# Eleven and fourteen steps between a second-layer head's scores and its turned scores and products, and minima rows sent by ScalarE's queue

## The chip, the cores and the metric

The kernel runs on all eight cores of one Trainium2 chip. Each core computes four of the 32 sequences, and the first sequence once more (its keys decide a mask that all share). The time is device microseconds of the slowest core. Runs of the kernel before: 623.99, 622.42 and 623.98 us, median 623.98.

## The reference, cut to what matters

Two decoder layers stand behind each other, each with 16 heads of 16 features on 256 tokens of 256 features.

```
# layer 1
x1 = LN(x);  x = x + softmax(q k^T / 4 + mask) v  Wo + bo          # attention kind 0
x = x + ctx Wg + bg
x = x + relu(LN(x) W1 + b1) W2 + b2                                 # "ffn0"
# layer 2
x1 = LN(x);  s = q k^T / 16;  blocks off by a router and causal     # attention kind 1
x = x + softmax(s) v  sa_out + b
x = x + softmax(cross attention of LN(x) on ctx) ca_out + b         # attention kind 2
x = x + relu(LN(x) W1 + b1) W2 + b2                                 # "ffn1"
```

Products are made of halves: a float32 operand is split into a high and a low part, and three matmuls (high by high, high by low, low by high) give one product. q and k are split into three bf16 parts, which are stacked on 96 partitions, so that one matmul gives a head's scores.

## The kernel before

**Slots.** The program is one stream of 13 attentions of 16 heads, 208 heads in all, in the order of `ATTENTIONS`: kind 0 for the sequences 0 to 4 (heads 0 to 79), then kind 1 and kind 2 of the four own sequences, mixed (heads 80 to 207; these are "direct" heads). Slot s is the step in which head s has its scores made. Every engine walks the same slots, from -10 to `LAST_SLOT`, and does in each the steps of the heads whose lag falls on it (`LAGS`), and the pieces of the schedule that stand there (`schedule`, `PIECES`): norms, turns, q and k (`q0`+`qk0` for the first 8 heads, `q1`+`qk1` for the last 8), `v`, the output product (`tro`, `out`), and the feed-forward parts (`up`, `down`). TensorE's order in a slot is scores, pieces, turn, products (`TENSOR_ORDER`).

**A direct head.** Slot j: TensorE makes the scores in `SC`, VectorE takes the minimum of each row (L832, or L838 with the mask). After four heads GpSimd splits the minima into three bf16 rows (L647 to L653, lag 1), TensorE turns them (L1142, lag 2), VectorE copies them to `min_rows` (L860, lag 3), and SyncE's queue sends them into rows 96 to 98 of `QS` (L530). Then, at the lag of "turn", TensorE makes the scores a second time, the other way round and with the minimum taken off, in `PT` (L1127, L1128). ScalarE takes the exponential twice, once rounded to `PH` (L705) and once whole to `PR` (L708); VectorE (L882) or GpSimd (L663) takes `PL` = `PR` - `PH`, by `LOW_ON_POOL`, which a planner fills from tables of work. TensorE multiplies `PH` and `PL` by `V` (L1160, "products"); sums and outputs close a group of four.

**Rings.** `PT` has 2 buffers, `PH` and `PL` have 3, `PR` 3. The exponentials of head j wait until the products of head j-3 are made (`av_done`), and the turn of head j until the exponentials of head j-2 are. `QS` and `KS` have 3 buffers of 8 heads ("halves"): half h is stacked from `parts` by 12 DMAs on SyncE's queue (L515, L516), after GpSimd has made the low part of q and k (L606), and after the last head of half h-3 has been turned. The scores of the first head of a half wait for all 12.

**SyncE's queue** holds a plan sorted by slot: loads, the stacks, the minima rows, the stores. GpSimd does in a slot the minima's split and the outputs, then the pieces, and the low halves of heads last. ScalarE does the exponentials first and then the pieces; it sends the weights at the start (L675) and no other DMA.

**Offsets.** Below, "offset n" is the slot n after the first of an attention, so slot 120 is offset 8 of the attention of heads 112 to 127. Direct builds of q and k stand at offset 8 of the attention before theirs (`qk0`).

Of the kernel before, what the change touches and what calls it, by code (L numbers as in the profile page):

```python
# [15 lines left out]
P = 128  # L16
# [3 lines left out]
H, HD = 16, 16  # L20
HH = H // 2
# [11 lines left out]
ROWS = len(QSLOTS) * HD  # L33
# [34 lines left out]
GROUP = 4  # L68
LAGS = dict(scores=(0, 0), minimum=(0, 0), exps=(1, 9), turn=(2, 8), high=(3, None), low=(3, 9), products=(4, 10),
            sums=(5, 11), outputs=(5, 11), min_split=(None, 1), min_turn=(None, 2), min_copy=(None, 3))  # L70
NG = H // GROUP
# [20 lines left out]
def heads_at(step, slot):  # L92

    return [j for j in range(HEADS) if lag(step, j) is not None and j + lag(step, j) == slot]


def batches_at(step, slot):

    return [j // GROUP for j in heads_at(step, slot) if j % GROUP == GROUP - 1]

FFN_OF = {"ffn0": 0, "ffn1": 1}
# [6 lines left out]

BUILD_SHIFT = [8, 0, 0, 2, 0, 0, 0, 6, 6, 6, 6, 6, 6]
AFTER_SHIFT = [0, 0, 0, 0, 0, 6, 6, 6, 6, 6, 6, 6, 6]  # L110

# [22 lines left out]
def schedule():  # L134
# [12 lines left out]
    for g, (a, b) in enumerate(ATTENTIONS):  # L147
        start, end = H * g, after(a, b)
        n = (0, 2, 3)[a]
        first = start - H + o["build"] + BUILD_SHIFT[g]  # L150
        if a == 1:
# [5 lines left out]
        if a == 2:  # L157
            add(first, "build2", b, (o["tr"] - 1, "trc"))
        add(first, f"build{a}", b, (0, f"stats{n}"), (o["norm"], f"norm{n}"), (o["tr"], f"tr{n}"), (o["q0"], "q0"),
            (o["qk0"], "qk0"), (o["v"], "v"), (o["q1"], "q1"), (o["qk1"], "qk1"), (o["qk1"] + 1, f"row{n}"))  # L160
        turned_at = first + o["qk1"] + 1
        if a == 0:
# [105 lines left out]
def program(nc, x, ctx_in, mask, weights, small, rows, rw1, out):  # L268
    with ExitStack() as stack:
# [8 lines left out]
        def sem(name):  # L278
            if name not in made:
                made[name] = stack.enter_context(nc.semaphore(name))  # L280
            return made[name]
# [84 lines left out]
        def min_known(j):  # L366

            return sem(f"rows_in{j // GROUP % 2}"), 16 * ((j // GROUP - FIRST_DIRECT // GROUP) // 2 + 1)
# [97 lines left out]
        def stream(first_steps, last_steps, piece):  # L466

            for slot in range(FIRST_SLOT, LAST_SLOT + 1):
                for name, step in first_steps:
                    for j in heads_at(name, slot):  # L470
                        step(j)
                for name, stage_name, b in pieces_at(slot):
                    piece(name, stage_name, b)
                for name, step in last_steps:
                    for j in heads_at(name, slot):
                        step(j)
# [5 lines left out]
        def _(sp):  # L482
# [40 lines left out]

            def put_min(i):

                n = i - FIRST_DIRECT // GROUP
                sp.wait_ge(sem("min_copied"), n + 1)
                half = i * GROUP // HH
                r, h8 = half % 3, i * GROUP % HH
                sp.dma_start(QS[r][ROWS:STACK, h8:h8 + GROUP, :].rearrange("p h (t q) -> p (h t) q", q=P),  # L530
                             min_rows[:, :]).then_inc(sem(f"rows_in{i % 2}"), 16)

            def store(b):
# [12 lines left out]
            for slot, name, k, b in PIECES:  # L546
                if name in ("qk0", "qk1"):
                    g, c = AT[int(k[5]), b], int(name[2])
                    at = stack_slot(slot, g, c)
                    plan += [(at + n, stack_pairs, (g, c, 2 * n)) for n in range(3)]  # L550
            plan += [(slot, put_min, (i,)) for slot in range(FIRST_SLOT, LAST_SLOT + 1) for i in batches_at("min_copy", slot)]
            plan += [(slot + 1, store, (b,)) for slot, name, k, b in PIECES if name == "down3" and k == "ffn1"]
# [117 lines left out]
        def _(act):  # L670
# [28 lines left out]
            def exps(j):  # L699
# [14 lines left out]
                ins.then_inc(sem("exp_done"), 1)  # L714

            def piece(name, k, b):
                if name == "unit":
# [55 lines left out]
            for n in range(AHEAD):  # L773
                load_unit(n)
            stream([("high", high), ("exps", exps)], [], piece)

# [568 lines left out]
```

## Time and profile before

| | us |
|---|---|
| median of 3 runs | 623.98 |
| profiled execution | 627.74 |
| its span (core 1, the slowest; the others 612.0 to 620.4) | 625.9 |
| heads 96 to 207 from first scores to last, core 1 | 271.5 |
| from the last head's scores to the end | 55.7 |

Busy shares of the span: TensorE 77%, VectorE 70%, ScalarE 56%, GpSimd 49%. The views to read are the list of waits, the busy time in stretches that follow the attentions, and the timeline of one engine around a wait.

### The profile page before, as it was taken

The numbers are of one execution on the slowest core, as the hardware profiler recorded it, in microseconds if no ns is written. First come the engines' busy times: TensorE is split into PE (matmuls) and PEld (weight loads), VectorE is DVE, ScalarE is ACT, GpSimd is POOL, SyncE is SP. The second block draws the span as 40 slices with busy tenths as digits, with TensorE's granted clock in tenths as the row PEclk, the third lists the DMA queues.
The fourth block names the chain that finished last, engine by engine and source line by source line (L and its number), as shares of the span: only waits on it lengthen the run. The fifth ranks groups of instructions, "written<-read, shape, count | busy, mean of one in ns | idle before, by whom it ended". The sixth has DMA issues, their size and how long they took to land.

```text
span 625.9 us, 13212 instructions; the slowest of 8 cores (612.0 to 625.9 us)
## 1 busy us (share of the span) xinstructions
PE 484.2 (77%) x4569; PEld 432.4 (69%) x4569; DVE 440.3 (70%) x1281; ACT 353.1 (56%) x761; POOL 305.6 (49%) x453
## 2 busy tenths in 40 slices
PE   3759977996977997988876678667689677777857
PEld 3659866996976887887765566546578456565847
DVE  6869989688878888776567577575767665666332
ACT  2437876784765776735545444553465563575703
POOL 2433315335323542455748566574766665576610
PEclk9957579898889898998988686876898867797968
DMA  7698903201302213010213021220300302100000
GB/s 201 124 170 163 185 27 82 73 14 52 91 0 52 70 27 85 10 52 2 53 36 86 3 69 36 69 53 22 82 19 23 107 11 52 52 2 19 2 17 18
DMA packets 56866, 36.09 MB, mean 58 GB/s; under 512 B 6880, under 2 KB 52960, under 8 KB 56800
## 3 DMA queue, kind: packets, MB, share of 16 engines
q1 hardware_dynamic: 52624, 27.64, 17.9%
q10 hardware_dynamic: 4176, 7.60, 5.5%
q8 instruction: 37, 0.61, 0.4%
q14 instruction: 29, 0.24, 0.1%
HBM read 13.53 MB, written 1.05 MB: 23 GB/s over the span
## 4 chain that ended last, share of the span: by engine, by line
PE 43%; DVE 18%; POOL 11%; issue 9%; SPq 8%; ACT 5%; DMA 5%; DVEq 0%; POOLq 0%; ACTq 0%; PEldq 0%
PE T L1066 8%; PE T L1068 7%; PE T L1067 7%; PE SC L1097 4%; SPq L515 4%; PE PT L1108 4%; PE AV L1160 4%; PE T L1184 4%; SPq L516 4%; DVE xhat L909 4%; POOL PL L663 3%; DVE PL L882 3%; DMA QS<-min_rows 2%; DVE PR L847 2%; PE PT L1128 2%
## 5 line engine op out<-in xcount | busy, mean ns | idle before, releaser
L1160 PE MATMUL AV<-V,PH 128*128 128x49 bf16 x768 | 76.3, 197 | 53.8 <-POOL PL L663 47.5
L1160 PEld LDWEIGHTS AV<-V,PH 128*128 128x128 f16 x768 | 61.8, 104 | 66.4 <-POOL PL L663 52.0
L705 ACT ACTIVATE PH<-PT 128x512 f16<-128x512 f32 (+1 forms) x128 | 69.6, 544 | 65.2 <-PE PT L1128 64.6
L1097 PE MATMUL SC<-KS,QS 96*128 96x256 bf16 (+1 forms) x416 | 89.2, 302 | 8.0 <-DMA KS<-parts 8.0
L663 POOL TENSOR_TENSOR PL<-PR,PH 128x384 f16<-128x384 f32 (+1 forms) x77 | 81.1, 1059 | 12.3 <-ACT PR L708 12.2
L1066 PE MATMUL T<-XH,WH 128*128 128x256 f32 x232 | 78.6, 339 | 3.2 <-DVE XL L915 1.5
L1160 PE MATMUL AV<-V,PL 128*128 128x49 bf16 x768 | 74.1, 194 | 0.0
L713 ACT ACTIVATE PR<-PR,nmax 128x256 f32<-128x256 f32 x160 | 72.2, 503 | 2.2 <-DVE nmax L847 1.9
L1067 PE MATMUL T<-XL,WH 128*128 128x256 f32 x232 | 71.4, 308 | 0.0
L1068 PE MATMUL T<-XH,WL 128*128 128x256 f32 x232 | 70.8, 305 | 0.0
L847 DVE CUSTOM_DVE_ANT_0 PR<-SC,mask_add 128x256 f32<-128x256 f32 x160 | 60.7, 416 | 13.9 <-PE SC L1097 13.6
L708 ACT ACTIVATE PR<-PT 128x512 f32<-128x512 f32 (+1 forms) x128 | 70.0, 547 | 0.0
L620 POOL TENSOR_TENSOR hl<-hf,hh 128x512 fp32r<-128x512 f32 x32 | 41.1, 1285 | 57.2 <-ACT hh L763 57.2
L1128 PE MATMUL PT<-QS,KS 99*128 99x256 bf16 (+1 forms) x256 | 59.5, 302 | 8.5 <-DMA QS<-min_rows 7.9
L725 ACT ACTIVATE XH<-T 128x512 fp32r<-128x512 f32 x36 | 21.5, 598 | 70.4 <-PE T L1184 70.4
L1108 PE MATMUL PT<-ident,PR 128*128 128x128 f32 x320 | 58.0, 312 | 3.1 <-DVE PL L882 2.5
L604 POOL CAST parts<-rest 128x512 bf16<-128x512 f32 x26 | 16.7, 643 | 88.6 <-DVE rest L944 88.6
L882 DVE TENSOR_TENSOR PL<-PT,PH 128x512 f16<-128x512 f32 x80 | 54.8, 686 | 5.6 <-ACT PH L696 5.5
L1160 PEld LDWEIGHTS AV<-V,PL 128*128 128x128 f16 x768 | 56.9, 105 | 2.6
L832 DVE TENSOR_REDUCE nmin<-SC 128x2 f32<-128x512 f32 x64 | 43.3, 681 | 21.7 <-PE SC L1097 21.6
L696 ACT ACTIVATE PH<-PT 128x512 f16<-128x512 f32 x80 | 47.3, 592 | 19.8 <-PE PT L1108 19.3
L882 DVE TENSOR_TENSOR PL<-PR,PH 128x512 f16<-128x512 f32 (+1 forms) x51 | 43.9, 861 | 17.0 <-ACT PR L708 17.0
(151 smaller groups left out, 1459.9 us busy)
## 6 DMA issues: line engine op xcount, KB each, us to landing
QS<-parts SPq DMA_DIRECT2D x156, 64.0 KB, 2.8
KS<-parts SPq DMA_DIRECT2D x156, 64.0 KB, 2.7
X<-weights ACTq DMA_DIRECT2D x17, 256.0 KB, 5.1
ctx_tok<-ctx_in SPq DMA_DIRECT2D x9, 256.0 KB, 3.4
spare<-weights ACTq DMA_DIRECT2D x6, 256.0 KB, 4.7
hf<-weights ACTq DMA_DIRECT2D x6, 256.0 KB, 4.4
X<-x SPq DMA_DIRECT2D x5, 256.0 KB, 5.3
mask_add<-mask SPq DMA_DIRECT2D x5, 256.0 KB, 2.7
```

What stands on the lines that cost most here:

```text
L663: pool.tensor_tensor(PL[j % RING_T][:, at, :], turned_probs(j), PH[j % RING_T][:, at, :], ALU.subtract).then_inc(sem("p_low_pool"), 1)
L708: act.activation(turned_probs(j), PT[j % 2][:, at, :], ACT.Exp, scale=-1.0).then_inc(sem("exp_done"), 1)
L713: ins = act.activation(probs, probs, ACT.Exp, bias=nmax[:, j % RING_P, qt:qt + 1], scale=-1.0)
L847: ins = dve.tensor_tensor_reduce(out=PR[:, j % RING_P, qt, :], in0=SC[j % 2][:, qt, :], in1=mask_add[b % 2][:, qt, :], scale=1.0, scalar=3 ...
L882: dve.tensor_tensor(PL[j % RING_T][:, at, :], source, PH[j % RING_T][:, at, :], ALU.subtract).then_inc(sem("p_low"), 1)
L1066: pe.matmul(out, sh, mh, start=first, stop=False, skip_group_check=not lone)
L1067: pe.matmul(out, sh, ml, start=False, stop=False, skip_group_check=not lone)
L1068: return pe.matmul(out, sl, mh, start=False, stop=last, skip_group_check=not lone)
L1097: ins = pe.matmul(SC[j % 2][:, qt, 0:n], QS[r][0:ROWS, h8, qt * P:(qt + 1) * P], KS[r][0:ROWS, h8, 0:n], start=True, stop=True)
L1108: ins = pe.transpose(PT[j % 2][:, block_of(0, kc, qt), :], PR[:, j % RING_P, qt, kc * P:(kc + 1) * P], ident[:, :])
L1128: ins = pe.matmul(into, KS[r][:, h8, kc * P:(kc + 1) * P], QS[r][:, h8, q0:S], start=a != 1, stop=True)
L1160: ins = pe.matmul(AV[:, qt * GROUP + h % GROUP, :], half[j % RING_T][:, block_of(a, kc, qt), :], V[g % 2][:, kc, h, :], start=(kc == 0 and ...
```

## The change

Three things are changed.

1. Lags of direct heads: turn 8 to 11, exponentials and low halves 9 to 12, products 10 to 14, sums and outputs 11 to 15. The kind 0 lags stay. Between a head's turn and its products stand three slots, not two. The kernel has 4 slots more at its end.
2. The minima rows are sent by ScalarE's queue, as the last step of the slot in which VectorE copies them, no longer by SyncE's.
3. Pieces move with the lags. All that follows a direct attention starts 4 slots later (`AFTER_SHIFT` 6 to 10). Of a direct build, `q1` and `qk1` now stand together at offset 12 (`qk1` was at 13), and `v` at offset 15 (was 10). The first two direct builds also start 6 slots later. `LOW_ON_POOL` comes out with 73 heads, not 77.

```diff
-LAGS = dict(scores=(0, 0), minimum=(0, 0), exps=(1, 9), turn=(2, 8), high=(3, None), low=(3, 9), products=(4, 10),
-            sums=(5, 11), outputs=(5, 11), min_split=(None, 1), min_turn=(None, 2), min_copy=(None, 3))
+LAGS = dict(scores=(0, 0), minimum=(0, 0), exps=(1, 12), turn=(2, 11), high=(3, None), low=(3, 12), products=(4, 14),
+            sums=(5, 15), outputs=(5, 15), min_split=(None, 1), min_turn=(None, 2), min_copy=(None, 3))
...
-BUILD_SHIFT = [8, 0, 0, 2, 0, 0, 0, 6, 6, 6, 6, 6, 6]
-AFTER_SHIFT = [0, 0, 0, 0, 0, 6, 6, 6, 6, 6, 6, 6, 6]
+LATE_BUILD = dict(build=4, norm=1, tr=2, q0=4, qk0=4, q1=8, qk1=8, v=11)
+
+BUILD_SHIFT = [8, 0, 0, 2, 0, 0, 0, 0, 0, 0, 0, 0, 0]
+AFTER_SHIFT = [0, 0, 0, 0, 0, 10, 10, 10, 10, 10, 10, 10, 10]
...
-        first = start - H + o["build"] + BUILD_SHIFT[g]
+        late = {**o, **LATE_BUILD} if a else o
+        first = start - H + late["build"] + BUILD_SHIFT[g]
...
-            (o["qk0"], "qk0"), (o["v"], "v"), (o["q1"], "q1"), (o["qk1"], "qk1"), (o["qk1"] + 1, f"row{n}"))
-        turned_at = first + o["qk1"] + 1
+            (o["qk0"], "qk0"), (late["v"], "v"), (late["q1"], "q1"), (late["qk1"], "qk1"), (late["qk1"] + 1, f"row{n}"))
+        turned_at = first + max(late["qk1"], late["v"]) + 1
...
+            def put_min(j):
+
+                if j % GROUP != GROUP - 1:
+                    return
+                n = (j - FIRST_DIRECT) // GROUP
+                act.wait_ge(sem("min_copied"), n + 1)
+                r, h8 = j // HH % 3, j % HH - GROUP + 1
+                act.dma_start(QS[r][ROWS:STACK, h8:h8 + GROUP, :].rearrange("p h (t q) -> p (h t) q", q=P),
+                              min_rows[:, :]).then_inc(min_known(j)[0], 16)
...
-            stream([("high", high), ("exps", exps)], [], piece)
+            stream([("high", high), ("exps", exps)], [("min_copy", put_min)], piece)
```

TensorE, before, in slot 121 (after the scores of head 121). `PT1` takes head 113; the number of `PH` is that of the head modulo 3.

```order
L1127 MATMUL PT1<-mask_turned,ident_b 128x256
L1128 MATMUL PT1<-QS2,KS2 128x256
L1127 MATMUL PT1<-mask_turned,ident_b 128x128
L1128 MATMUL PT1<-QS2,KS2 128x128
L1142 MATMUL AV<-ident_b,min_parts1 24x128
L1160 MATMUL AV<-V0,PH0 128x49
L1160 MATMUL AV<-V0,PL0 128x49
```

The same slot in the changed kernel:

```order
L1126 MATMUL PT0<-mask_turned,ident_b 128x256
L1127 MATMUL PT0<-QS1,KS1 128x256
L1126 MATMUL PT0<-mask_turned,ident_b 128x128
L1127 MATMUL PT0<-QS1,KS1 128x128
L1141 MATMUL AV<-ident_b,min_parts1 24x128
L1159 MATMUL AV<-V0,PH2 128x49
L1159 MATMUL AV<-V0,PL2 128x49
```

Before, head 113 is turned and head 111 is multiplied by V; now heads 110 and 107 are.

GpSimd, before, from the middle part of q and k in slot 120 on (`parts0` is the first half, `V0` the values):

```order
L604 CAST parts0<-rest0 128x512
L606 TENSOR_TENSOR parts0<-rest0,parts0 128x512
L663 TENSOR_TENSOR PL0<-PR,PH0 128x384
L632 TENSOR_TENSOR o_tok<-osum,orec 128x2x64
L613 CAST V0<-rest1 128x32x16
L615 TENSOR_TENSOR V0<-rest1,V0 128x32x16
L663 TENSOR_TENSOR PL0<-PR,PH0 128x384
```

In the changed kernel, from the same piece on, up to the second half's:

```order
L593 CAST parts0<-rest0 128x512
L595 TENSOR_TENSOR parts0<-rest0,parts0 128x512
L652 TENSOR_TENSOR PL0<-PR,PH0 128x384
L621 TENSOR_TENSOR o_tok<-osum,orec 128x2x64
L652 TENSOR_TENSOR PL2<-PR,PH2 128x384
L652 TENSOR_TENSOR PL0<-PR,PH0 128x384
```

The values no longer stand between the two halves of q and k. The first low half behind `parts0` is head 111's before and head 108's now.

SyncE's queue, before, while the half of heads 112 to 119 is stacked:

```order
L515 DMA QS2<-parts0 16x8x256
L516 DMA KS2<-parts0 16x8x256
L530 DMA QS0<-min_rows 3x8x128
L515 DMA QS2<-parts0 16x8x256
L516 DMA KS2<-parts0 16x8x256
```

ScalarE in the changed kernel, around slot 122:

```order
L694 ACTIVATE PH2<-PT0 128x384
L697 ACTIVATE PR<-PT0 128x384
L712 DMA QS2<-min_rows 3x8x128
L694 ACTIVATE PH0<-PT1 128x384
L697 ACTIVATE PR<-PT1 128x384
```

The DMA of the minima has left the middle of the stack and stands between the exponentials of two heads.

## Rows read from the trace of the kernel before

**Rows 1.** The page's first line.
```profile
span 625.9 us, 13212 instructions; the slowest of 8 cores (612.0 to 625.9 us)
```

**Rows 2.** Waits, whole run: engine line <- waited for: us in total, times, longest.
```profile
PE AV L1160 <- POOL PL L663: 47.5, 29, 4.5
...
PE PT L1128 <- DMA QS<-min_rows: 7.9, 4, 3.1
...
PE PT L1127 <- DMA QS<-min_rows: 6.8, 6, 2.1
```

**Rows 3.** Stretches: from:to, length, busy us of each engine, granted clock, DMA.
```profile
338.70:375.10 36.40, 26.45 (x263) 21.98 (x262) 24.03 (x96) 17.41 (x40) 22.55 (x41) 0.76 0.17 45
...
410.20:452.10 41.90, 26.66 (x266) 21.56 (x262) 27.80 (x104) 20.22 (x43) 26.54 (x44) 0.73 0.21 54
...
494.10:537.30 43.20, 27.91 (x264) 21.58 (x261) 28.84 (x56) 20.51 (x41) 27.65 (x45) 0.74 0.18 47
...
570.20:625.90 55.70, 39.29 (x334) 35.51 (x329) 20.74 (x37) 23.53 (x47) 18.44 (x22) 0.82 0.03 11
```

**Rows 4.** Timeline of TensorE: start, us, operation, [idle before <- releaser].
```profile
323.29 0.20 PE L1160 MATMUL AV<-V,PH 128*128 128x49 bf16 x1 [3.71 <-POOL PL L663]
...
360.10 0.20 PE L1160 MATMUL AV<-V,PH 128*128 128x49 bf16 x1 [3.71 <-POOL PL L663]
...
374.81 0.22 PE L1160 MATMUL AV<-V,PH 128*128 128x49 bf16 x1 [3.04 <-POOL PL L663]
...
397.26 0.18 PE L1160 MATMUL AV<-V,PH 128*128 128x49 bf16 x1 [1.63 <-POOL PL L663]
...
518.07 0.23 PE L1160 MATMUL AV<-V,PH 128*128 128x49 bf16 x1 [4.22 <-POOL PL L663]
```

**Rows 5.** Timeline of GpSimd, slot 120.
```profile
359.14 0.90 POOL L663 TENSOR_TENSOR PL<-PR,PH 128x384 f16<-128x384 f32 x1
```

**Rows 6.** Timeline of TensorE: first scores of slots 112, 113, 127, 128, 130, 136.
```profile
338.75 0.33 PE L1097 MATMUL SC<-KS,QS 96*128 96x128 bf16 x2
...
339.40 0.33 PE L1097 MATMUL SC<-KS,QS 96*128 96x128 bf16 x2
...
371.11 0.33 PE L1097 MATMUL SC<-KS,QS 96*128 96x128 bf16 x2
...
375.06 0.60 PE L1097 MATMUL SC<-KS,QS 96*128 96x256 bf16 x2
...
378.02 0.42 PE L1097 MATMUL SC<-KS,QS 96*128 96x256 bf16 x2
...
388.62 0.60 PE L1097 MATMUL SC<-KS,QS 96*128 96x256 bf16 x2
```

**Rows 7.** SyncE's queue: stacks of heads 128 to 143, and one minima row.
```profile
359.20 0.61 SPq L515 DMA_DIRECT2D QS<-parts  x1
...
364.25 0.74 SPq L530 DMA_DIRECT2D QS<-min_rows  x1
...
372.02 0.56 SPq L515 DMA_DIRECT2D QS<-parts  x1
...
378.88 0.58 SPq L516 DMA_DIRECT2D KS<-parts  x1
```

**Rows 8.** One line's instructions: of L515 the landing, of the minima rows the issue.
```profile
DMA to landing us min/median/max: 2.6/2.8/7.2
...
L530 SPq DMA_DIRECT2D QS<-min_rows x32: 698/747/862, 279.5 to 579.1; - x32
```

**Rows 9.** Timeline of TensorE, two of the twelve matmuls of a piece.
```profile
354.70 0.28 PE L1066 MATMUL T<-CH,WH 128*128 128x256 f32 x1
354.82 0.28 PE L1067 MATMUL T<-CL,WH 128*128 128x256 f32 x1
```

**Rows 10.** Timelines of VectorE and ScalarE, slot 126.
```profile
370.53 0.20 DVE L860 COPY min_rows<-AV 24x128 bf16<-24x128 bf16 x1
...
371.15 0.49 ACT L705 ACTIVATE PH<-PT 128x384 f16<-128x384 f32 x1 [1.29 <-PE PT L1128]
```

More of the change, by code:

```diff
@@ L94, in heads_at @@
     return [j for j in range(HEADS) if lag(step, j) is not None and j + lag(step, j) == slot]
-def batches_at(step, slot):
-    return [j // GROUP for j in heads_at(step, slot) if j % GROUP == GROUP - 1]
 FFN_OF = {"ffn0": 0, "ffn1": 1}
@@ L522, in stack_slot @@
                 return max(slot + 1, last + lag("turn", last) if half >= 0 and direct(last) else slot)
[L524 to L531, printed above, removed]
             def store(b):
@@ L550, in _ @@
                     plan += [(at + n, stack_pairs, (g, c, 2 * n)) for n in range(3)]
-            plan += [(slot, put_min, (i,)) for slot in range(FIRST_SLOT, LAST_SLOT + 1) for i in batches_at("min_copy", slot)]
             plan += [(slot + 1, store, (b,)) for slot, name, k, b in PIECES if name == "down3" and k == "ffn1"]
```

## The prediction

> **What bounds the kernel now.** I read the list of waits first. TensorE walks the slots in order, so whatever stops it stops the stream. Two of its waits belong to this change: the products wait for GpSimd's low half, 47.5 us in 29 places, and the turns wait for the minima rows, 7.9 + 6.8 = 14.7 us in 10 places [rows 2]. Then the stretches that follow the attentions [rows 3]: in the three of about 36 to 43 us that are shown from the middle of the second layer, no engine is busy for more than about three quarters, and TensorE's granted clock is 0.73 to 0.76, so it goes at the lower level, 1.2 GHz, for about half of the time. The second layer is bound by latency, not by any engine's work: that speaks for more distance between the steps. Last, the timeline around one of the waits. In slot 120 q and k of the next attention are made, GpSimd has to wait for VectorE's rest of them, makes their parts until 359.1, and only then takes the low half of head 111 (0.90 us) [rows 5]; TensorE stands for 3.71 us before that head's products, in slot 121, until 360.10 [rows 4].
>
> How fast a slot can be is seen from the scores of slots 112 and 113, 0.65 us apart at the full clock, and of slots 128 and 130, 2.96 us for two, at the lower one [rows 6]. So a slot without a piece is worth 0.65 to 1.5 us on TensorE; I take 1.2, since ScalarE's two exponentials alone come near 1 us (0.49 us for one of kind 1 [rows 10]).
>
> **The lags: the waits for GpSimd.** Products come three slots behind the turn, not two. Of the waits of 47.5 us, five stand behind the parts of `qk0`: from 3.71 at 323.29 to 4.22 at 518.07, with 1.63 as the smallest [rows 4], 17.2 in all (3.71, 3.71, 1.63, 3.90, 4.22). In the changed order GpSimd still takes a low half right behind these parts in four of them, and its products come one slot later than they do now: each wait is shorter by 1.2 us. In the fifth the first low half stands one slot later again, and I keep 1.4. That leaves about 12 us. A second kind stands behind `qk1` and the row (3.04 at 374.81 [rows 4]; 19 us in the whole run with those that follow). There the first low half on GpSimd is now that of two slots later, and its products four slots behind the piece: these go. Of the small rest, 11 us, I keep 4. So 47.5 becomes 12 + 4 = 16, **-31 us**. Bounds: the extra slot may be worth only 0.65 (then 14.5 stay of the first kind), and the whole 11 of the rest may stay: -22. At best only 6 us stay: -41.
>
> **The minima rows.** They have to land before the turn, 5 slots after the copy, not 2. The longest chain now is queue plus landing: the row of 364.25 went out behind 8 DMAs of the stack [rows 7], and one takes 0.75 us to issue [rows 8]. Three slots more are at least 2 us, and the queue behind which they waited is gone: all 14.7 us go, **-14.7**.
>
> **What ScalarE pays.** 32 issues of 0.75 us are 24 us [rows 8], on an engine that is busy for about half of each stretch [rows 3]. It also waits there for VectorE's copy; with it are held the exponentials of the next head, and behind them the low half and the products. The copy of slot 126 begins at 370.53 and lasts 0.20, and ScalarE could not have gone on before 371.15 in any case, as it waited for the turn [rows 10]. The issue then ends about 0.3 us late. With a slot more behind the exponentials this mostly hides. Bounds 0 to 24 us; I take **+1**. If the cover is gone, it is a rival, below.
> The Trainium skill (DMA: Bandwidth & Descriptors, "Issuing engines are not separate DMA queues") says that issuing from several engines saves only the sequencer's time to issue, usually small beside the transfer. By that rule the move would be worth nothing in itself. The row here shows twelve issues in 372.02 to 379.5, 7.4 us, against a landing of 2.8 [rows 7, 8], so on this queue the issue is the larger part; the sum above needs neither.
>
> **The new wait: the stacks.** Half h of `QS` and `KS` may only be filled when the last head of half h-3 is turned, and that comes three slots later. From the turn in slot 127 (after 371.11) to the scores of slot 136 at 388.62 there are 17.1 us now [rows 6]. The stack takes 372.02 to 378.88 to issue, 0.6 for the last, and lands 2.8 us after its start, at 381.7 [rows 7, 8]: 10.2 us from the turn, margin 6.9. In the changed kernel the turn is in slot 130. Out of the window go slots 127 to 129 (371.5 to 378.02, 6.5 us [rows 6]) and most of slot 130 (0.9), and the minima wait in it (0.9): 17.1 - 8.3 = 8.8 us, against 10.2 needed. TensorE waits some 1.5 us at this clock and up to 4.5 us at the full clock. I take 2.2. This holds for the second halves of four attentions (scores of slots 120, 136, 152 and 184), 9 us; in the others feed-forward pieces fill the window. For first halves the queue starts at the end of the parts, 359.20 for slot 128 [rows 7], and 9.8 us later the stack has landed, as no minima row stands in it any more. TensorE would be at slot 128 after five slots, two of them with a piece of twelve matmuls (0.12 us each at the full clock [rows 9]) behind the end of the wait for head 108: 8 to 12 us. A wait of 0 to 2, 1 us for each of six: 6 us. Together **+15**; bounds 5 and 26.
>
> **The pieces and the ends.** The builds of the first two direct attentions are put on slots that are already full: q, k and the output share slots 72 and 88. In the first layer four pieces of twelve matmuls, 1.4 us each [rows 9], lose their cover at worst: 0 to 5.8 us, I take **+2.5**. At the end four slots are added. The stretch of 55.7 us behind the last scores [rows 3] takes in four heads more, 0.65 to 1.5 us each [rows 6], and the same work leaves the slots 84 to 94, where the lag opens: 0 to +4, I take **+2**. Nothing in the last feed-forward part changes.
>
> **Sum.** -31 - 14.7 + 1 + 15 + 2.5 + 2 = -25.2 us. On the profiled execution's 627.74 us (span 625.9 [rows 1], 1.8 around it) that is 602.5, a factor of 0.960. On the median of 623.98 it is **599 us**.
>
> **The rivals.**
> *The clock comes back as well.* The pauses that go are those after which TensorE runs at the lower level (0.73 to 0.76 granted [rows 3]). Were it at 0.9 in the four stretches of this kind, the 26.5 us of busy TensorE in each [rows 3] would take 26.5 x 0.74/0.9 = 21.8, 19 us less in all, of which the stacks then hold back some 7: 12 us more. That gives 587. For it: every long pause shrinks. Against it: a pause at each half takes their place.
> The Trainium skill (TensorE: Matmul & The Clock Gate, "HAM oscillation — how this bites in real kernels") describes matmul streams that swing between the two levels because they wait for others, and by it the loss is larger than the wait itself; the granted clocks of these stretches agree.
> *The stacks bind.* The cycle "turn of the old half, twelve DMAs, scores of the new one" takes over: 2.5 us at each of 13 halves, 32 us instead of 15, for which the half-used margins of today speak. 616 us.
> *The slot is none.* The exponentials of head j have to wait for the products of head j-3, which now stand in the slot just before; so the third slot may only lengthen the wait for the ring, and the 47.5 us stay, at other places. Then -14.7 + 15 + 5.5 = +6, less what moves off `qk1`: 624 us, no change. Against it: the exponentials (1 us) and the low half (0.9 us [rows 5]) fit into the three slots with 1 us to spare.
> *ScalarE is held (slower).* At each of 32 minima rows it stands until the copy and issues for 0.75 us; if copies come a slot late, because VectorE does them behind its sums and its pieces, 1.4 us for each are lost to the exponentials and, with a ring of three, to the products: 32 x 1.35 = 43 us in place of 1. -25 + 42 = +17: 641 us. It becomes slower as soon as each costs over 0.8 us. Against it: the copy of slot 126 was there before ScalarE could go on [rows 10].
>
> **How the numbers follow.** Forecast 0.52 (own range 591 to 608), clock 0.12, stacks 0.22, no slot 0.06, ScalarE 0.08. A change of 0.3% (1.9 us) is about what a measurement of this kernel can tell. Faster 0.86, the same 0.06, slower 0.08. The range of 8 in 10 goes from 586, which takes in the clock's case in part, to 616, with most of the stacks' case.
>
> **What would show it.** In the profile after: the products' wait for GpSimd near 16 us, with what is left right behind `parts` at offset 8; no wait of a turn for the minima rows; a new wait of the scores for `KS<-parts`, 1 to 3 us at most halves; ScalarE's DMA just before its next exponential; the stretches of 36 to 43 us down to 31 to 35; the end longer by 2 to 7 us. Wrong I am if TensorE's waits for GpSimd or ScalarE sum to over 35 us, or if the scores' new wait is over 30.

## The result and the profile after

The changed kernel takes 618.85 us (median of five runs, 616.9 to 619.85) against 623.98 us before (five runs). The ratio is 0.990, with a 95% interval of 0.986 to 0.994: faster by 5 us, 1.0%, not by 25, and above the range's upper end of 616. The profiled execution took 618.85 us, its span is 617.0 us on core 3.

The page's first line and its busy times:

```profile
span 617.0 us, 13208 instructions; the slowest of 8 cores (605.8 to 617.0 us)
...
PE 476.3 (77%) x4569; PEld 430.4 (70%) x4569; DVE 434.1 (70%) x1285; ACT 354.1 (57%) x761; POOL 307.1 (50%) x449
```

The waits of the changed kernel, TensorE's alone (who waited, for whom, us in total, times, longest):

```profile
PE T L1183 <- DVE xhat L908: 50.7, 21, 4.5
PE AV L1141 <- POOL min_parts L642: 20.6, 15, 3.1
PE AV L1159 <- POOL PL L652: 12.0, 5, 3.2
PE AV L1159 <- DVE min_rows L859: 9.3, 7, 1.7
PE SC L1096 <- DMA KS<-parts: 6.8, 6, 3.0
```

The same view of the kernel before, for those of them that [rows 2] does not hold:

```profile
PE T L1184 <- DVE xhat L909: 33.8, 20, 3.7
...
PE SC L1097 <- DMA KS<-parts: 8.0, 1, 8.0
```

There the wait for the split of the minima (L1142 <- L653) is 1.9 us and that for the copy of the rows (L1160 <- L860) 1.1 us.

What was aimed at went: the products' wait for GpSimd fell from 47.5 to 12.0 us, the turns' wait for the minima rows from 14.7 us to nothing. What came is in no line of the prediction's sum: 16.9 us more for `xhat`, the normed input that TensorE turns; 18.7 more for the split of the minima; 8.2 more for their copy. Together that is 43.8 of the 50.2 us.

The span is 8.9 us shorter. TensorE's idle time, span less busy, is 141.7 us before and 140.7 after. So nearly all of the 8.9 us between these two cores are in busy time: the same 4569 matmuls took 7.9 us less, at a mean granted clock of 0.862 instead of 0.839. The mean of all eight cores says it more sharply: the span fell by 4.4 us (617.3 to 613.0), busy time by 8.4 (477.2 to 468.8), and idle time rose by 4.0 (140.2 to 144.2). In the stretches that answer to [rows 3] (after: slots 112 to 127, 144 to 159, 176 to 191, and from the last scores to the end):

```profile
334.70:370.00 35.30, 24.90 (x264) 21.54 (x262) 23.73 (x97) 17.62 (x41) 22.40 (x40) 0.81 0.18 47
...
403.40:440.80 37.40, 25.60 (x263) 21.48 (x264) 24.97 (x98) 19.53 (x41) 24.65 (x40) 0.77 0.20 56
...
482.50:520.60 38.10, 26.39 (x264) 21.52 (x261) 24.62 (x48) 20.74 (x41) 25.85 (x40) 0.76 0.19 51
...
554.90:617.00 62.10, 45.04 (x397) 41.40 (x393) 22.92 (x42) 27.10 (x54) 23.38 (x28) 0.84 0.04 14
```

They went from 36.4, 41.9 and 43.2 us to 35.3, 37.4 and 38.1, where 31 to 35 were expected. The last one grew from 55.7 to 62.1. Heads 96 to 207 take 253.1 us, not 271.5 (253.0 and 267.1 in the mean of eight cores; some 30 of 2010 matmuls are no longer in that stretch). What was won there is again busy time, 15.5 of the 18.4 us; idle time fell by 2.9. Much of it was paid back outside: the slots 80 to 95 take 2.2 us more (40.8 against 38.6) and the end 6.4 more. The slots 0 to 79 take 3.9 us more between these two cores, but 0.8 in the mean of eight.

**Where the new waits sit.** The timeline of GpSimd around slot 112 of the changed kernel, whose scores are made at 334.74:

```profile
335.91 0.64 POOL L602 CAST V<-rest 128x512 bf16<-128x512 f32 x1 [0.54 <-DVE rest L935]
336.62 1.15 POOL L604 TENSOR_TENSOR V<-rest,V 128x512 bf16<-128x512 f32 x1
337.72 0.52 POOL L636 CAST min_parts<-nmin 128x8 bf16<-128x8 f32 x1
...
338.86 0.20 POOL L642 TENSOR_TENSOR min_parts<-min_rest,min_parts 128x8 bf16<-128x8 f32 x1
```

and waits of TensorE in the timeline of the same kernel: for the split, for `xhat` (with VectorE's statistics ahead of it), for a stack, and behind `parts`:

```profile
339.11 0.23 PE L1141 MATMUL AV<-ident_b,min_parts 128*24 128x128 bf16 x1 [2.62 <-POOL min_parts L642]
...
344.00 0.74 DVE L892 BATCH_NORM_STATS2 bn<-X 128x6 f32<-128x256 f32 x2
...
347.54 0.66 PE L1183 MATMUL T<-ident,xhat 128*128 128x128 f32 x4 [1.89 <-DVE xhat L908]
...
351.34 0.50 PE L1096 MATMUL SC<-KS,QS 96*128 96x128 bf16 x2 [1.43 <-DMA KS<-parts]
...
359.38 0.20 PE L1159 MATMUL AV<-V,PH 128*128 128x49 bf16 x1 [2.52 <-POOL PL L652]
```

The values `V` now stand at offset 15, one slot ahead of a split of the minima (offset 16, the next attention's 0). GpSimd goes in order: it waits for the rest of `V`, works 1.8 us on it, and only then splits; TensorE wants the split one slot later and stands 2.62 us. This comes at every attention from head 112 on (2.62, 2.51, 3.09, 2.51, 2.32 and 1.15 us in slots 113, 129, 145, 161, 177, 193), 14.2 of the 20.6 us. The wait for `xhat` shown here is the chain of a build's norm: statistics on VectorE at 344.00, the root on GpSimd, `xhat`, and TensorE's turn of it at 347.54, two slots behind the statistics. The chain takes 3.5 us, with TensorE waiting 1.89 of them. The same place in the timeline of the kernel before:

```profile
344.67 0.74 DVE L893 BATCH_NORM_STATS2 bn<-X 128x6 f32<-128x256 f32 x2
...
349.80 1.12 PE L1184 MATMUL T<-ident,xhat 128*128 128x128 f32 x4 [0.52 <-DVE xhat L909]
```

There 5.1 us lay between the two, and TensorE waited 0.52 us: the chain got shorter too, but by less than the slots over which it lies. The six such builds from head 96 on wait 9.9 us where they waited 5.0. The larger part of the rise is at the norms of three feed-forward parts, whose turns wait 3.47, 4.10 and 4.54 us where they waited 0, 0 and 0.79. One of them in the timelines of TensorE, before and after:

```profile
536.99 0.22 PE L1160 MATMUL AV<-V,PH 128*128 128x49 bf16 x1 [4.37 <-POOL PL L663]
...
531.93 0.66 PE L1183 MATMUL T<-ident,xhat 128*128 128x128 f32 x4 [4.10 <-DVE xhat L908]
```

Before, TensorE stood 4.37 us for GpSimd's low half just ahead of the turn, and when it came to this turn at 537.7, `xhat` had been ready since 537.1, 4.7 us after its statistics began (4.6 in the changed kernel). In the changed kernel the wait for the low half is gone, and nearly all of its length is spent on `xhat` instead. The stacks hold the scores of a second half by 1.43 us only, since the slots ahead of them hold other waits.

### The profile page after: what moved, and what is told of

The parts are those of the page before. It is cut to its first block, busy times and chain, and to the rows that moved or that the text cites. A ratio compares the mean times of both kernels' runs of the same rounds, so it can differ in the third digit from the quotient of the medians.

```text
span 617.0 us, 13208 instructions; the slowest of 8 cores (605.8 to 617.0 us)
## 1 busy us (share of the span) xinstructions
PE 476.3 (77%) x4569; PEld 430.4 (70%) x4569; DVE 434.1 (70%) x1285; ACT 354.1 (57%) x761; POOL 307.1 (50%) x449
## 4 chain that ended last, share of the span: by engine, by line
PE 45%; DVE 20%; POOL 12%; issue 8%; ACT 6%; SPq 4%; DMA 4%; ACTq 0%; DVEq 0%; POOLq 0%; PEldq 0%
PE T L1065 9%; PE T L1067 9%; PE T L1066 9%; PE PT L1107 4%; PE SC L1096 4%; PE AV L1159 4%; DVE xhat L908 3%; SPq L514 2%; PE T L1183 2%; DVE PL L881 2%; DVE PR L846 2%; PE T L1045 2%; DMA spare<-weights 2%; POOL hl L609 2%; SPq L515 2%
## 5 line engine op out<-in xcount | busy, mean ns | idle before, releaser
L1159 PE MATMUL AV<-V,PH 128*128 128x49 bf16 x768 | 74.2, 194 | 24.2 <-POOL PL L652 12.0
L1096 PE MATMUL SC<-KS,QS 96*128 96x256 bf16 (+1 forms) x416 | 85.5, 291 | 8.5 <-DMA KS<-parts 6.8
L652 POOL TENSOR_TENSOR PL<-PR,PH 128x512 f16<-128x512 f32 (+1 forms) x73 | 77.5, 1067 | 15.3 <-ACT PR L697 15.2
L1065 PE MATMUL T<-XH,WH 128*128 128x256 f32 x232 | 80.9, 349 | 3.3 <-DVE XL L914 2.3
L1066 PE MATMUL T<-XL,WH 128*128 128x256 f32 x232 | 74.2, 320 | 0.0
L1067 PE MATMUL T<-XH,WL 128*128 128x256 f32 x232 | 73.8, 318 | 0.0
L1183 PE MATMUL T<-ident,xhat 128*128 128x128 f32 x92 | 20.1, 357 | 50.7 <-DVE xhat L908 50.7
L1065 PEld LDWEIGHTS T<-XH,WH 128*128 128x128 f32 x232 | 54.1, 233 | 6.8 <-DVE XL L914 3.4
L1127 PE MATMUL PT<-QS,KS 99*128 99x256 bf16 (+1 forms) x256 | 56.8, 290 | 1.7 <-ACT PR L697 1.4
L724 ACT ACTIVATE XH<-T 128x512 fp32r<-128x512 f32 x36 | 21.5, 596 | 61.9 <-PE T L1183 61.8
L881 DVE TENSOR_TENSOR PL<-PR,PH 128x384 f16<-128x384 f32 (+1 forms) x55 | 43.2, 786 | 18.4 <-ACT PR L697 18.2
```

Of the source, the lines that this page charges most:

```text
L652: pool.tensor_tensor(PL[j % RING_T][:, at, :], turned_probs(j), PH[j % RING_T][:, at, :], ALU.subtract).then_inc(sem("p_low_pool"), 1)
L881: dve.tensor_tensor(PL[j % RING_T][:, at, :], source, PH[j % RING_T][:, at, :], ALU.subtract).then_inc(sem("p_low"), 1)
L1065: pe.matmul(out, sh, mh, start=first, stop=False, skip_group_check=not lone)
L1066: pe.matmul(out, sh, ml, start=False, stop=False, skip_group_check=not lone)
L1067: return pe.matmul(out, sl, mh, start=False, stop=last, skip_group_check=not lone)
L1096: ins = pe.matmul(SC[j % 2][:, qt, 0:n], QS[r][0:ROWS, h8, qt * P:(qt + 1) * P], KS[r][0:ROWS, h8, 0:n], start=True, stop=True)
```

## The experiments

Each was timed beside the kernel before on the same chip, whose medians there were 624.1 to 625.3 us. Four chips were used: one for e1, e3, e4 and e6, one for e5, e7, e8 and e10, one for e11 and e12, one for e13. Between chips the ratios are the safer comparison. The changed kernel's own ratio is 0.990 (0.986 to 0.994), from its comparison above.

### e1: the values two slots later

```diff
-LATE_BUILD = dict(build=4, norm=1, tr=2, q0=4, qk0=4, q1=8, qk1=8, v=11)
+LATE_BUILD = dict(build=4, norm=1, tr=2, q0=4, qk0=4, q1=8, qk1=8, v=13)
```

> The changed kernel with v of a direct build two slots later (offset 17 in place of 15). In the changed kernel TensorE waits 20.6 us for GpSimd's split of the minima (MATMUL AV<-ident_b,min_parts), mostly at offset 1, one slot behind v. Theory A (v on GpSimd stands right ahead of the split at offset 16 and makes it late): the waits at offset 1 go, the total falls from 20.6 to under 10 us, and the time falls by 5 to 10 us against the changed kernel (618.9), to 609 to 614. Theory B (the split is late because GpSimd is simply loaded, wherever v stands): the wait stays within 4 us of 20.6 or comes back as a wait for PL, and the time stays within 2 us.

Measured: 607.56 us, ratio 0.971 (0.964 to 0.977). The wait for the split fell to 6.7 us, in the list of waits of e1:

```profile
PE AV L1159 <- POOL PL L652: 15.5, 11, 3.0
...
PE AV L1141 <- POOL min_parts L642: 6.7, 7, 1.4
```

and in GpSimd's timeline of e1 the split is made ahead of `V`:

```profile
333.46 0.19 POOL L636 CAST min_parts<-nmin 128x8 bf16<-128x8 f32 x1
...
336.79 0.64 POOL L602 CAST V<-rest 128x512 bf16<-128x512 f32 x1 [1.44 <-DVE rest L935]
```

The time fell by 11.3 us against the changed kernel (12 by the two ratios), where 5 to 10 were expected. So one number in one table is worth more than the whole change. With `V` in the better place the kernel is 17.7 us faster than the kernel before on the same chip (625.28); the bad place gave some 11 or 12 of them back. In the mean of eight cores it is idle time that went, 144.2 to 132.8 us. `xhat` stayed at 50.2 us.

### e3: the minima rows back on SyncE's queue, all else changed

```diff
-            stream([("high", high), ("exps", exps)], [("min_copy", put_min)], piece)
+            stream([("high", high), ("exps", exps)], [], piece)
...
+            plan += [(slot, put_min, (i,)) for slot in range(FIRST_SLOT, LAST_SLOT + 1) for i in batches_at("min_copy", slot)]
```

> The changed kernel with the minima rows back on SyncE's queue, at their place in its plan (part 2 of the change undone alone). Theory A (the three slots alone make the rows land in time, the queue adds little): no wait of a turn for the rows, time within 2 us of the changed kernel. Theory B (SyncE's queue, which now waits longer for the turn of the old half, would hold the rows back behind the stacks): the turns wait 10 us or more for QS<-min_rows, and the stacks land about 1 us later, time 8 to 20 us above the changed kernel, that is near or over the kernel before.

Measured: 621.55 us, 0.996 (0.992 to 0.999), 2.7 us above the changed kernel, a little over the 2 us of theory A. No turn waits for the rows either way: with five slots from copy to turn, the lag alone does it. Scores wait 13.8 us for the stacks instead of 6.8, but 4.3 of these 7.0 us stand before the kernel's first scores (7.3 us against 3.0), where there are no rows yet. In the second layer it is 6.5 us against 3.8, where the rows stand among the stack's DMAs again. Given the lags, ScalarE's queue is worth about 3 us, with intervals that overlap, and what ScalarE pays for it doesn't show.

### e4: two slots between turn and products

```diff
-LAGS = dict(scores=(0, 0), minimum=(0, 0), exps=(1, 12), turn=(2, 11), high=(3, None), low=(3, 12), products=(4, 14),
+LAGS = dict(scores=(0, 0), minimum=(0, 0), exps=(1, 13), turn=(2, 12), high=(3, None), low=(3, 13), products=(4, 14),
```

> The changed kernel with turn, exponentials and low halves of direct heads one slot later (12, 13, 13), products still at 14: two slots between a turn and its products, as before, everything else as changed. Theory A (the third slot is what took the products' waits for GpSimd away): the wait AV<-V,PL for GpSimd rises from 12 us to 20 to 35 us, and the time by 8 to 20 us. Theory B (the waits went because qk1, v and the choice of low halves were moved, the third slot does nothing as the ring of three holds the exponentials anyway): the wait stays under 15 us and the time rises by less than 4 us, by the stacks that start a slot later.

Measured: 646.01 us, 1.034 (1.027 to 1.042), 27 us above the changed kernel.

Its waits of TensorE:

```profile
PE AV L1159 <- POOL PL L652: 38.4, 29, 3.6
```

The third slot is real: without it the products' wait for GpSimd is back at 38.4 us, above the 20 to 35 expected, and the time lost (8 to 20 us expected) about as much as that wait grew by, 26.4 us. The edit also moves the turn one slot later, which frees the buffers of the stacks a slot later; in the second layer the scores wait 9.7 us for them instead of 3.8, so not all of the 27 us is the products'. TensorE's idle time is 158.1 us, 17.4 more than in the changed kernel; its busy time is 10.1 more for the same matmuls.

### e7: the minima rows alone, in the kernel before

The kernel before, with `put_min` in ScalarE's stream as in the change's diff and nothing else.

> The kernel before with part 2 of the change alone: minima rows by ScalarE's queue, lags and pieces as before. Theory A (the rows were late in the kernel before because they stood behind the stacks in SyncE's queue): the turns' wait for QS<-min_rows falls from 14.7 us to under 5 us and the time by 5 to 12 us against the kernel before. Theory B (they are late because the copy and the landing alone fill the two slots): the wait stays over 10 us, and ScalarE's issues add 0 to 5 us. The sum in the prediction put ScalarE's own cost at 1 us; over 5 us here would show it mis-sized.

Measured: 615.68 us, 0.988 (0.984 to 0.991), 8.4 us below the kernel before.

Its waits of TensorE:

```profile
PE AV L1160 <- POOL PL L653: 50.4, 33, 4.9
PE T L1184 <- DVE xhat L909: 37.3, 20, 3.9
...
PE PT L1127 <- DMA QS<-min_rows: 3.5, 3, 1.4
```

So the second part of the change alone gives all that the change gives. The intervals of the two overlap: the new lags and the moved pieces together are worth nothing that this shows, although they take 38.4 us off the products' wait (50.4 to 12.0).

The Trainium skill (DMA: Bandwidth & Descriptors, "Issuing engines are not separate DMA queues") says that starting transfers from several engines saves only the issuing time, usually small beside the transfer. For one DMA the trace agrees: in the changed kernel too a stack DMA takes 0.58 us to issue and lands 2.8 us after its start. But twelve in one queue take 7 us to issue, and a row that stands behind them waits for that; here the time to issue is what the move saves, and it isn't small.

### e5 and e6: the statistics one slot earlier

```diff
-LATE_BUILD = dict(build=4, norm=1, tr=2, q0=4, qk0=4, q1=8, qk1=8, v=11)
+LATE_BUILD = dict(build=3, norm=2, tr=3, q0=5, qk0=5, q1=9, qk1=9, v=12)
```

with these numbers used for `norm`, `tr`, `q0` and `qk0` of a late build; e6 has v=14 and is to be read against e1.

> The changed kernel with the statistics of the direct builds and the context's turn one slot earlier, v where the change has it (offset 15). Theory A (length of the chain statistics, root, xhat): xhat's wait falls by 10 to 15 us from 50.7 as in the run with v late, and the time by 3 us or more against the changed kernel. Theory B (the stack of the second half, released by the turn at offset 2, is the next bound at offset 8): the wait for KS<-parts rises by 5 to 10 us, and the time stays within 2 us of the changed kernel.

> The changed kernel with v two slots later (offset 17) and, in the direct builds, the statistics one slot earlier (offset 3) and the context's turn one slot earlier, norm and turn where they were. In the changed kernel the turns of the normed input wait 50.7 us for VectorE's xhat, 33.8 before. Theory A (the chain statistics, GpSimd's root, xhat has a fixed length of some 3 us and the slots in front of the turn have become shorter than that): the waits at offset 6 (1.5 to 2.4 us each, seven builds) fall by half or more, xhat in all to 36 to 44 us, and the time by 4 to 8 us more than with v alone. Theory B (the stacks take over as soon as TensorE is faster there, since the second half's scores at offset 8 have no margin left): xhat's wait falls, the wait of the scores for KS<-parts rises by the same, and the time is that of v alone within 2 us.

Measured: e5 615.77 us, 0.989 (0.983 to 0.994); e6 610.80 us, 0.977 (0.971 to 0.983). TensorE's waits for `xhat` and those that rose, in e5:

```profile
PE T L1183 <- DVE xhat L908: 35.0, 14, 4.5
...
PE AV L1141 <- POOL min_parts L642: 31.3, 19, 2.7
...
PE SC L1096 <- DMA KS<-parts: 13.6, 6, 5.5
```

and in e6:

```profile
PE T L1183 <- DVE xhat L908: 35.6, 14, 4.5
...
PE SC L1096 <- DMA KS<-parts: 20.8, 10, 8.4
...
PE AV L1141 <- POOL min_parts L642: 14.3, 11, 2.4
```

Of the wait for `KS<-parts`, 5.5 us in e5 and 8.4 in e6 stand before the kernel's first scores, as 3.0 do in the changed kernel and 8.1 in e1. In both, 15 us of `xhat` wait go, all those at a build's turn in the second layer among them, and about as much comes back: in e5 10.7 at the split and 4.3 at the stacks of the second layer, in e6 against e1 7.6 and 9.1. e5's ratio can't be told from the changed kernel's, e6 comes out 3.2 us above e1, its interval overlapping. So the wait for `xhat` at the builds is no loss that this edit can take away by itself: when it goes, TensorE stands somewhere else. The long waits at the feed-forward norms (4.10 and 4.54 us) stay in both, and no run moved those.

### e8: the work behind an attention one slot earlier

e1, with `AFTER_SHIFT` 9 in place of 10.

> The changed kernel with v at offset 17 and everything that follows an attention one slot earlier (AFTER_SHIFT 9, not 10), which also makes the kernel one slot shorter. Theory A (each of the four slots added at the end costs 1 to 1.6 us): the time behind the last head's scores is 1 to 1.6 us shorter than with v late, and the time falls by about as much. Theory B (the turn of the output now stands right behind the outputs, and waits for them): TensorE waits for o_tok in eight places, and the time stays or rises.

Measured: 614.16 us, 0.986 (0.980 to 0.993), 6.6 us above e1. The end from the last scores to the last product is 28.6 us against 29.5, but products wait 15.1 us for the sums (`osum`) instead of 6.3, and 17.8 for GpSimd instead of 15.5, and the turn of the output waits 6.8 us for `o_tok` in six places, the sign of theory B. The longer end isn't cured by pulling what follows.

### e10: e1 with GpSimd's low halves ahead of its pieces

```diff
-            stream([("min_split", min_split), ("outputs", outputs)], [("low", low_half)], piece)
+            stream([("min_split", min_split), ("outputs", outputs), ("low", low_half)], [], piece)
```

The first list is what an engine does in a slot ahead of the pieces, the second what it does behind them.

> The changed kernel with v at offset 17 and GpSimd's low halves ahead of its pieces in a slot, not behind them. Theory A (what is left of the products' wait for PL comes from the low half that stands behind the parts at offset 8): that wait falls from 15.5 us to under 5 us, the parts end at most 1 us later, and the time falls by 2 to 8 us against the run with v late (607.6). Theory B (the stack of the first half, which starts at the end of the parts, bounds the stretch, and the products' wait only hides it): the products' wait goes but the scores at offset 0 wait for KS<-parts by as much, and the time stays within 2 us or rises.

Measured: 604.94 us, 0.973 (0.967 to 0.980). The products' wait for GpSimd fell from e1's 15.5 to 3.7 us, and the scores' wait for the stacks rose by 4.9 (11.3 to 16.2), with 2.9 more for the copy of the rows; the time can't be told from e1's. With the long lags that wait no longer sets the time by an amount that these runs can tell.

### e13, e7 and e11: the order and the rows, alone and together

e13 is the kernel before with the line of e10 and nothing else; e11 has that line and the rows sent by ScalarE. Lags and pieces are those of before in both.

> The kernel before with GpSimd's low halves ahead of its pieces, and nothing else. With the rows sent by ScalarE the same edit gave 23 us (615.7 to 592.7). Theory A (the two causes are independent): the wait for PL falls to 20 to 30 us, the minima rows' wait stays at 10 us or more, and the time is 18 to 25 us under the kernel before, about 603. Theory B (they cover each other: with TensorE earlier, the rows, still on SyncE's queue, are the next to be late): the rows' wait rises to 20 us or more, and the gain is under 15 us.

> The kernel before with the minima rows on ScalarE's queue and GpSimd's low halves ahead of its pieces in a slot; lags and pieces as before. Theory A (the products waited for the order of GpSimd's work, not for a lack of distance): the wait for PL falls from 50.7 us to under 20 us with two slots between turn and products, and the time falls by 10 us or more below the run with the rows alone (615.7), to 600 or less. Theory B (the distance is needed: the low half is ready too late even at the head of its slot, and the parts of q and k, now behind it, start their stacks later): the wait for PL stays over 30 us or turns into one for KS<-parts, and the time stays within 4 us of 615.7.

| in the kernel before | rows by SyncE | rows by ScalarE |
|---|---|---|
| low halves behind the pieces | 1 | 0.988 (0.984 to 0.991), e7 |
| low halves ahead of the pieces | 0.998 (0.995 to 1.000), e13 | 0.948 (0.944 to 0.953), e11 |

In us against the kernel before on the same chip: the order alone -1.3, the rows alone -8.4, both -32.2 (592.72). The waits of e13 say why one alone brings so little:

```profile
PE T L1184 <- DVE xhat L909: 40.6, 20, 3.7
PE PT L1127 <- DMA QS<-min_rows: 23.0, 7, 6.0
PE AV L1160 <- POOL PL L663: 16.0, 19, 1.8
PE PT L1128 <- DMA QS<-min_rows: 13.0, 5, 5.5
```

The products' wait fell by 31.5 us, and the turns' wait for the minima rows rose from 14.7 to 36.0. One of them in e13's timelines of VectorE, SyncE's queue and TensorE:

```profile
357.06 0.20 DVE L860 COPY min_rows<-AV 24x128 bf16<-24x128 bf16 x1
...
362.69 0.74 SPq L530 DMA_DIRECT2D QS<-min_rows  x1
...
364.75 0.39 PE L1127 MATMUL PT<-mask_turned,ident_b 128*128 128x256 bf16 x1 [4.66 <-DMA QS<-min_rows]
```

The row is ready at 357.3 and goes out 5.4 us later, behind the stack's DMAs. In the kernel before, with GpSimd's 47.5 us of waits in the slots between, only 14.7 us of this showed. With the rows alone (e7) it is the other way round: their wait falls to 4.2 us (3.5 and 0.6), and GpSimd's 50.4 us stay. Only e11 brings both down at once, to 25.5 and 2.0 us. Its page:

```profile
span 590.0 us, 13212 instructions; the slowest of 8 cores (582.8 to 590.0 us)
...
PE 469.8 (80%) x4569; PEld 416.7 (71%) x4569; DVE 438.7 (74%) x1281; ACT 353.1 (60%) x761; POOL 305.2 (52%) x453
```

and its waits of TensorE:

```profile
PE T L1184 <- DVE xhat L909: 45.1, 22, 3.9
PE AV L1160 <- POOL PL L653: 25.5, 31, 1.8
```

The wait for GpSimd is above the 20 us that theory A named, the time below its 600. TensorE's idle time is 120.2 us, 21.5 less than before, and its busy time 14.4 less. The stretches of e11 for slots 112 to 127 and 144 to 159, at granted clocks of 0.88 and 0.80:

```profile
331.30:360.80 29.50, 23.29 (x257) 18.95 (x258) 23.11 (x96) 17.09 (x40) 21.92 (x41) 0.88 0.23 61
...
391.70:425.00 33.30, 25.46 (x267) 19.48 (x263) 26.08 (x102) 19.66 (x42) 24.56 (x42) 0.80 0.21 55
```

In GpSimd's timeline of e11 the low half now goes ahead of the parts of q and k, while those are still waiting for VectorE:

```profile
346.52 0.91 POOL L653 TENSOR_TENSOR PL<-PR,PH 128x384 f16<-128x384 f32 x1
348.08 0.61 POOL L594 CAST parts<-rest 128x512 bf16<-128x512 f32 x1 [0.65 <-DVE rest L944]
```

### e12: the first two direct builds where they were

e10, with `BUILD_SHIFT` at -6 for the first two direct builds, so that they stand off the full slots again.

> The changed kernel with v at offset 17, low halves ahead of the pieces on GpSimd, and the builds of the first two direct attentions six slots earlier, where they were before the change. Theory A (those builds lost their cover when they moved onto slots 72 and 88, 2.5 us in the prediction): the stretch from head 80 to head 96, 40.8 us in the changed kernel and 38.6 before, falls by about 2 us, and the time by 2 to 3 us against 604.9. Theory B (the stretch is longer by the opening of the lag, not by the builds): it stays within 0.7 us of 40.8 and the time within 1 us.

Measured: 603.97 us, 0.967 (0.962 to 0.972), 1.0 us below e10. The slots 80 to 95 take 40.0 us against 40.8 in e10 and the changed kernel, with 38.6 before. So some 0.8 of the 2.2 us are the builds. The rest is put down to the opening of the lag, which no run shows alone. e12 ran on e11's chip, with the same order on GpSimd and the same queue for the rows. It differs by the lags and the pieces that move with them, and is 11.3 us slower.

Where these us lie can be read from the two traces, between the slowest cores (600.9 and 590.0 us):

| stretch | e12 | e11 |
|---|---|---|
| up to the first scores of slot 80 | 257.2 | 260.6 |
| slots 80 to 95 | 40.0 | 38.6 |
| heads 96 to 207 | 241.5 | 237.9 |
| last scores to the last product | 30.4 | 23.9 |
| behind it | 31.7 | 29.1 |

9.1 us are at the end, 6.5 of them before the last product, where four more slots have to run out. So with the order mended, more distance costs, and most of the cost is paid once, when the stream of heads ends.

## Why the prediction was wrong, step by step

**The step that failed** is in the sum: it took -45.7 us of waits off at full value and named one thing that would be late next, the stacks. The terms of what was removed came out nearly exactly, and the time did not follow: 50.2 us of waits went, 43.8 came at places that have no term in the sum. For heads 96 to 207, where all of this stands, the sum gives -45.7 + 1 + 15 = -29.7 us; they took 18.4 less between the slowest cores and 14.1 in the mean of eight, nearly all of it busy time.

- *Waits for GpSimd, -31.* 47.5 became 12.0, not 16. What is left are five waits (2.76, 2.52, 0.72, 2.84, 3.17 us), each behind the parts of `qk0`, where 12 us were worked out. Of the small rest nothing stayed, where 4 were kept. Place and size right.
- *Minima rows, -14.7.* Right as a wait. Its reason was two reasons at once: e3 shows that the lag does it without the queue, e7 that the queue does most of it (to 4.2 us) without the lag.
- *ScalarE, +1.* Nothing contradicts it. The move is a gain in both settings, -2.7 us in e3's comparison and -8.4 in e7. Its 32 issues take 0.73 us each. The rival of a held ScalarE (641) falls.
- *Stacks, +15.* The margin did go, from 6.9 us to none, and the scores do wait for `KS<-parts`, but 3.8 us in the second layer in five places (0.94, 1.43, 0.23, 0.91, 0.25). The window was worked out as if the other slots ran without waits. The waits for the split and for `xhat` fill it. The stacks' rival (616) names nearly the right time by a mechanism that the trace doesn't show; the stacks come up only where other waits are taken away (12.3 us of the second layer in e6).
- *First builds, +2.5, and end, +2.* Slots 80 to 95 took 2.2 us more, 0.8 of it by the builds (e12). The end took 6.4 more where 2 were taken, so this term was mis-sized by 4.4 us: from the last scores to the last product 25.0 became 30.4, which is 1.35 us for each of four more heads, the upper end of the bounds, and nothing of it came back at the lag's opening.
- *Not in the sum:* the split of the minima, +18.7. The diff and the order of the instructions showed `V` moved from offset 10 to offset 15, one slot ahead of the split on an in-order engine. It was counted only as work that leaves a bad place and not as work that arrives in one. e1 prices it at 11.3 us. And `xhat`, +16.9: a chain that got shorter by less than the slots over which it lies, from 5.1 to 3.5 us at the build shown above and from 4.7 to 4.6 at the feed-forward norm. e5 and e6 show this for the builds' part, where the time comes to rest elsewhere when that wait is taken away; for the feed-forward norms it is read from the two timelines above and no run tried it. Why the copy's wait rose by 8.2 us was not tried either.
- *The clock's rival.* It has the sign right, and more of the gain than the forecast's own mechanism: 0.76, 0.73 and 0.74 became 0.81, 0.77 and 0.76, and 7.9 us of busy time went in the whole run, 15.5 between heads 96 and 207 (12.7 in the mean of eight cores, some of it with those 30 matmuls). But the idle time that was to go with it stayed, so that the time is far from 587. What raised the clock is not shown. In e11, where no wait for GpSimd is longer than 1.8 us, those two of the stretches stand at 0.88 and 0.80.
- *The slot is none.* Refuted by e4 as it stood. Yet the mechanism that it named is in the list of waits of the changed kernel: ScalarE's exponentials wait for the products of head j-3, the ring.

```profile
ACT PH L694 <- PE AV L1159: 63.7, 55, 3.2
```

Before, they waited 64.6 us for the turn instead. The waits of TensorE for ScalarE stay small (1.8 us for `PR`), so it shows no loss by this.

What stays open: how much the lags would give by themselves, without moved pieces, was not tried. Nor was a stack with fewer DMAs tried. And of the 11.3 us between e12 and e11 the traces say where they lie, mostly at the end, but not which part of them is the lags' and which the moved pieces'.

## What to carry to other kernels

Where engines walk the same slots in order, the waits in a profile cover one another: taking 50 us of waits off TensorE moved its idle time by 1.0 us (and raised it by 4.0 in the mean of eight cores), while two edits worth 1.3 and 8.4 us alone gave 32.2 together. Before a wait is counted as won, list each other dependency of those slots with its length in us, and see which is late once the slots are shorter; then try the candidates in pairs. And ask of an in-order engine first what it does in the slot ahead of the urgent step (one line here, and one number in a table in e1), before steps are moved further apart; every piece that is moved arrives somewhere. Last, count what distance costs at the two ends of the stream, where nothing is left to fill the added slots.

## What the runs showed of the hardware

**VectorE's norm beside GpSimd.** The same instruction (`xhat`, 128x256) has two very different durations. Of 20 in the second half of the kernel before, the ten that have no GpSimd instruction beside them take 0.40 to 0.41 us each, and the ten that run beside a low half take 0.90 to 1.43 (three of them lie mostly beside another GpSimd instruction, of 1.26 us). In the changed kernel it is seven and thirteen. In slot 118, two of them in the timeline of the kernel before:

```profile
349.02 0.72 DVE L909 TENSOR_SCALAR xhat<-X,mv,rstd 128x256 f32<-128x256 f32 x2
```

and in the changed kernel's:

```profile
346.10 0.91 POOL L652 TENSOR_TENSOR PL<-PR,PH 128x384 f16<-128x384 f32 x1
346.17 1.32 DVE L908 TENSOR_SCALAR xhat<-X,mv,rstd 128x256 f32<-128x256 f32 x2
```

The low half starts 0.07 us ahead of it, the first of the two takes 0.99 us and ends 0.15 us after the low half, and the pair takes 0.60 us longer. That lies on the chain for which TensorE waits. All 20 together take 15.7 us before and 17.2 after, a net 1.5 us against 16.9 us of longer waits.
The Trainium skill (SBUF — State Buffer, "SBUF: two separate sides") tells of a pair of ports that GpSimd shares with some of VectorE's instructions (those in a two-port mode, or with two inputs in SBUF), and that whichever starts first holds to its end while the other is blocked; the durations agree with that. No run separated the two on purpose, so the cause is not shown here.

**Issue against landing.** On SyncE's queue a stack DMA is issued in 0.58 us and lands 2.8 us after its start, so of twelve in a row the issues, 7 us, are the larger part. A minima row costs ScalarE's queue 0.73 us (median of 32) and SyncE's 0.75 [rows 8].
